# Half of the second layer norm's tiles of groups 0 to 5 from ScalarE to GpSimd in a fused convolution and mixture-of-experts kernel

## What was changed

In groups 0 to 5 (`EARLY = 6`) GpSimd writes tiles 2 and 3 of `xc` with a `tensor_scalar` (times `rstd`, plus `nmr`), and ScalarE writes tiles 0 and 1 only. GpSimd's piece `pool_norm` stands in turn 16 n - 65, ahead of its other pieces of that turn, among them `fix_corner` of group n + 2 (lead 97). `turn_x` waits for both engines, and the wait ahead of the reuse of `nmr` counts ScalarE's halves anew. Groups 6 to 15 are as before.

```diff
+    EARLY = 6
...
+        xc2_pool = sem("xc2_pool")
...
+        def scalar_halves(groups):
+
+            return 2 * groups - min(max(groups, 0), EARLY)
+
...
             def mean_root(n):
                 g.wait_ge(rstd2, n + 1)
                 g.wait_ge(nmean_ready, n + 1)
-                wait_from_one(g, xc2_ready, 2 * (n - 1))
+                wait_from_one(g, xc2_ready, scalar_halves(n - 1))
                 g.tensor_tensor(nmr[:, n % 2, 0:R], nmean[:, n % 2], rstd[:, n % 4, 0:R], ALU.mult).then_inc(nmr2, 1)
+
+            def pool_norm(n):
+                if n < EARLY:
+                    g.wait_ge(nmr2, n + 1)
+                    wait_from_one(g, t2_done, n - 1)
+                    for r in range(R // 2, R):
+                        ins = g.tensor_scalar(xc[:, n % 2, r, 0:C - 1], x1[:, n, r, 0:C - 1], rstd[:, n % 4, r:r + 1],
+                                              nmr[:, n % 2, r:r + 1], ALU.mult, ALU.add)
+                    ins.then_inc(xc2_pool, 1)
...
-            pieces = ((minus_mean, MINUS), (mean_root, MEAN_ROOT), (share_sum, SHARE_SUM), (residual, RESIDUAL), (fix_corner, FIX), (spread, SPREAD), (spread_sum, SPREAD_SUM),
+            pieces = ((minus_mean, MINUS), (mean_root, MEAN_ROOT), (pool_norm, NORM_A), (share_sum, SHARE_SUM), (residual, RESIDUAL), (fix_corner, FIX), (spread, SPREAD), (spread_sum, SPREAD_SUM),
                       (final, FINAL))
...
             def second_norm(n):
-                normalise(n, R // 2, R)
+                if n >= EARLY:
+                    normalise(n, R // 2, R)
...
             def turn_x(n):
-                p.wait_ge(xc2_ready, 2 * n + 2)
+                p.wait_ge(xc2_ready, scalar_halves(n + 1))
+                p.wait_ge(xc2_pool, min(n + 1, EARLY))
```

## What the kernel has to compute

```python
# layer 0
x = x + conv(_ln_c(x), A, B, gate_A, gate_B, W_out, b_out, T=8)   # 7x7 taps, gates, a scan, h_final @ W_out + b_out
t = _to_tokens(x)                                                 # 128 channels per token
t = t + ffn(_ln_t(t), router_w, router_b, expert_w, expert_b)
...
def _ln_t(v, eps=1e-5):                 # over the channels of one token
    m = jnp.mean(v, axis=-1, keepdims=True)
    s = jnp.var(v, axis=-1, keepdims=True)
    return (v - m) / jnp.sqrt(s + eps)
...
def ffn(x, router_w, router_b, expert_w, expert_b):   # E = 8 experts, K = 2
    router_probs = jax.nn.softmax(x @ router_w + router_b, axis=-1)
    top_p, top_i = jax.lax.top_k(router_probs, K)
    top_p = top_p / jnp.sum(top_p, axis=-1, keepdims=True)
    expert_out = jnp.einsum('bnd,edc->bnec', x, expert_w) + expert_b
    gathered = jnp.take_along_axis(expert_out, top_i[..., None], axis=2)
    return jnp.einsum('bnk,bnkc->bnc', top_p, gathered)
```

## The kernel as it stood

| | |
|---|---|
| runs before | 266.30, 267.12, 267.78 us; median 267.12 us |
| profiled execution | 267.12 us, span of its slowest core 265.6 us (cores 263.4 to 265.6 us) |
| TensorE (PE) busy | 209.8 us, 79% of the span |
| VectorE (DVE) busy | 218.2 us, 82% |
| ScalarE (ACT) busy | 202.3 us, 76% |
| GpSimd (POOL) busy | 169.7 us, 64% |
| ScalarE's norm of the mixture, line 906 | 64 activations of 128x127, 28.8 us |
| the chain that ended last | 50% TensorE, 25% VectorE, 15% issue, 4% ScalarE, 1% GpSimd |

### Its profile

The page is one execution under the profiler, slowest core; times in us unless marked ns, Lnnn a source line. Parts: engine busy times, 40 slices in busy tenths (PEclk is TensorE's granted clock), DMA queues, the critical chain, the costliest instruction groups (busy, mean ns, idle before and its releaser), DMA issues.

```text
span 265.6 us, 8126 instructions; the slowest of 8 cores (263.4 to 265.6 us)
## 1 busy us (share of the span) xinstructions
PE 209.8 (79%) x1962; PEld 144.8 (55%) x1962; DVE 218.2 (82%) x901; ACT 202.3 (76%) x543; POOL 169.7 (64%) x364
## 2 busy tenths in 40 slices
PE   0005565777999999989789999999999997777881
PEld 0002122335999999657767666767666654433440
DVE  2688999986656674876789999999999999989775
ACT  2199979774267878767979988998989988766672
POOL 8933111638999644601235877897878787877883
PEclk9999868888999999999999999999999999999998
DMA  6935511289466764297000100111100111110012
GB/s 128 298 113 173 166 28 27 42 180 188 116 181 180 195 188 138 62 310 263 1 2 2 43 19 26 41 44 41 42 10 34 42 39 44 39 43 9 34 42 79
DMA packets 16628, 24.27 MB, mean 91 GB/s; under 512 B 7303, under 2 KB 8005, under 8 KB 16581
## 3 DMA queue, kind: packets, MB, share of 16 engines
q1 hardware_dynamic: 16581, 23.75, 31.7%
HBM read 19.02 MB, written 4.72 MB: 89 GB/s over the span
## 4 chain that ended last, share of the span: by engine, by line
PE 50%; DVE 25%; issue 15%; ACT 4%; DMA 3%; DVEq 1%; POOL 1%; SPq 0%; ACTq 0%; POOLq 0%
PE PS L1370 14%; PE PS L1444 8%; PE PS L1446 6%; PE PS L1445 6%; DVE stats L1037 5%; DVE work L1272 5%; PE PS L1398 4%; DMA hs<-xb 3%; PE PS L1407 2%; PE PS L1380 2%; DVE XN L1086 1%; DVE stats L1201 1%; DVE work L1145 1%; PE PS L1427 1%; PE PS L1429 1%
## 5 line engine op out<-in xcount | busy, mean ns | idle before, releaser
L888 ACT ACTIVATE work<-PS,wsel 128x128 f32<-128x128 f32 x256 | 79.0, 383 | 14.0 <-PE PS L1446 13.8
L1272 DVE SCALAR_TENSOR_TENSOR work<-PS,wsel,work 128x128 f32<-128x128 f32 x192 | 65.3, 341 | 8.3 <-PE PS L1446 2.2
L1444 PE MATMUL PS<-weh,XN 128*128 128x384 f16 (+1 forms) x128 | 44.9, 351 | 10.1 <-DVE work L1272 5.0
L1370 PE MATMUL PS<-toep,XN 128*128 128x112 f16 x768 | 43.8, 220 | 1.8 <-DVE XN L1086 1.6
L1446 PE MATMUL PS<-weh,XN 128*128 128x384 f16 (+1 forms) x128 | 45.0, 352 | 0.0
L1445 PE MATMUL PS<-wel,XN 128*128 128x384 f16 (+1 forms) x128 | 45.0, 351 | 0.0
L1370 PEld LDWEIGHTS PS<-toep,XN 128*128 128x128 f16 x768 | 43.3, 98 | 2.5 <-issue 2.3
L673 POOL TENSOR_TENSOR work<-work 128x512 f32<-128x512 f32 x31 | 39.5, 1274 | 3.2 <-ACT work L888 3.2
L906 ACT ACTIVATE work<-XN,nmr,rstd 128x127 f32<-128x127 f32 x64 | 28.8, 529 | 0.0
L1336 PE MATMUL PS<-XN,perm 128*128 128x512 f16 x36 | 17.8, 495 | 13.4 <-DVE XN L1081 8.2
L1444 PEld LDWEIGHTS PS<-weh,XN 128*128 128x128 f16 x128 | 12.4, 97 | 28.5 <-issue 23.8
(11 more groups left out here) (158 smaller groups left out, 540.2 us busy)
## 6 DMA issues: line engine op xcount, KB each, us to landing
toep<-tap_table SPq DMA_DIRECT2D x64, 128.0 KB, 3.2
hs<-xb SPq DMA_DIRECT2D x9, 512.0 KB, 6.8
XN<-xt SPq DMA_DIRECT2D x8, 512.0 KB, 10.2
y<-work SPq DMA_DIRECT2D x15, 256.0 KB, 2.0
raw<-expert_w SPq DMA_DIRECT2D x1, 512.0 KB
tap_table<-work SPq DMA_DIRECT2D x32, 16.0 KB
wlast<-expert_w SPq DMA_DIRECT2D x1, 448.0 KB
hs<-xb SPq DMA_DIRECT2D x1, 320.0 KB, 3.3
```

Source lines behind the costliest of these rows:

```text
L888: ins = a.activation(ys[:, r, e * C:(e + 1) * C], PY[2 * (r % 2) + 1][:, e * C:(e + 1) * C], ACT.Copy, scale=wsel[:, n % TD, r, DV + e:DV ...
L1272: v.scalar_tensor_tensor(out=acc[:, n % OD, r], in0=PY[2 * (r % 2)][:, e * C:(e + 1) * C], scalar=wsel[:, n % TD, r, e:e + 1], in1=acc[:, ...
L1370: ins = p.matmul(into[:, :, :, lo:hi], XN[:, c, xl, s * WB:s * WB + NBLK], taps[:, :, :, u:u + hi - lo, wl], start=t == 0, stop=t == len(t ...
L1444: p.matmul(bank, hi, wh[s], start=True, stop=False)
```

## Timing with the edit

Run time stayed within half a per cent, up by 0.26%.

| | before | changed |
|---|---|---|
| median | 266.85 us (12 runs, 266.29 to 267.78) | 267.51 us (12 runs, 266.93 to 267.83) |
| ratio | | 1.0026, 95% interval 1.0014 to 1.0038 |
| profiled execution, span of the slowest core | 265.6 us | 266.1 us |
| ScalarE busy, GpSimd busy | 202.3, 169.7 us | 198.4, 174.1 us |

The kernel became slower by 0.7 us, 0.26%. That is less than half a per cent, but clear of the measurement's spread. The question is why the mixture did not win from it.

A forecast was written before the change was run, and what follows sets the result against it. TensorE (9.92 of 10 us busy) and VectorE (9.64) were taken to bound the later pass, so only the run-up could pay. 0.8 gained less 0.4 gives 267.1 - 0.4 = 266.7 us, range 265.4 to 268.0.

The forecast's parts named there:

- Only a group of the run-up can pay, and only group 1 does.: Mixture from 121 us: only groups 0 to 3 can pay, since later TensorE sets the pace; gain counted for group 1.
- The shorter norm buys up to 0.8 us.: Group 1 in the run-up: ScalarE's four activations of 1.63 us become two of some 0.85, buying up to 0.8 us.
- GpSimd's two instructions take 1.15 us.: GpSimd's norm of a run-up group: two instructions of about 0.57 us each, by its like operation of the first stage.
- The corner fix of group 2 delays the projection by 0.4 us.: GpSimd's fix behind its new norm begins near 122.65, not 121.70; the projection goes from 122.58 to about 123.0.
- After group 1 VectorE has no wait in the run-up; the sum takes nothing for what comes behind.: Run-up after group 1: VectorE has no wait there; its 1.34 us idle from 128 to 138 us caps further gain.
- its way to a slower kernel: Fixes of groups 2 to 5 each hold back a projection by 0.4 us, VectorE gives nothing back: 268.7 us.
- The shift passes to the end nearly whole.: From the run-up to the kernel's end: TensorE's shift of 0.4 us passes on nearly whole, 267.1 to 266.7 us.
- GpSimd's work is otherwise free.: GpSimd's norm beside other engines: the prediction's sum charged only the delayed corner fix of group 2, 0.4 us.

## Review

### Why the prediction was wrong

The forecast was 0.4 us faster, as a gain of 0.8 us from ScalarE's shorter norm of group 1 less 0.4 us for the delayed corner fix of group 2. The kernel became 0.7 us slower. The time, 267.51 us, lay within the range of 265.4 to 268.0 us and within the half per cent, but on the other side of the kernel before (266.85 us).

**The main cause.** GpSimd's new norm stands in its queue, which runs strictly in the order written, ahead of the corner fix of a later group, a 0.2 us multiplication on the input of the projection with W_out; TensorE's projection waits for the fix, and VectorE's residual for the projection. That costs 0.8 us, as much as the relief of ScalarE gives. (The mixture is counted below from the first residual to the end, as the mean of the 8 cores.) With the two pieces swapped and nothing else changed, the mixture took 147.37 us instead of 148.18. With idle work of the same length put into the kernel before, group 4's residual came 13.74 us after the first with the work ahead of the fix and 12.89 us with it behind: 0.85 us for the order, without any change to ScalarE (0.64 us of it are left at the end on the seven cores whose clock stayed whole). With ScalarE's norm halved and GpSimd's left out the mixture took 146.96 us against 147.77 in the kernel before, a gain of 0.81 us. The sum of the change is -0.81 (relief) + 0.81 (order) + 0.41 (what the swapped order still lacks to the relief alone) = +0.41 us of mixture, inside the 0.4 to 1.0 us that the interval of the timed ratio allows.

**Step by step.**

- *Only a group of the run-up can pay, and only group 1 does.* Right. With GpSimd's norm in group 1 alone, the start of group 4 came 0.66 us earlier, 12.23 us after the first residual instead of 12.89, as with all of groups 0 to 3.
- *The shorter norm buys up to 0.8 us.* Right: VectorE's wait of 1.05 us for group 1's router matmuls fell to 0.39 in the changed kernel, and to 0.29 without GpSimd's norm.
- *GpSimd's two instructions take 1.15 us.* They took 0.92. The miss cost nothing. The operation of the first stage that the figure came from writes with a stride, this one does not; whether that makes the difference is not shown.
- *The corner fix of group 2 delays the projection by 0.4 us.* It did so by 0.51 us (6.50 instead of 6.00 us from the first residual to that of group 2). The estimate had the projection start 0.35 us after the fix, and it started 0.67 us after it (123.20 against 122.53), as TensorE waits for the fix ahead of the bias matmul already, which goes before the projection.
- *After group 1 VectorE has no wait in the run-up; the sum takes nothing for what comes behind.* **This is the step that failed.** It held for gains. For losses it did not: an engine without a wait has only so much slack ahead of each operand. The fix of group 4, behind the norm of group 2, came late enough that VectorE waited 0.23 us for a projection where it had waited for nothing. Against the kernel before, VectorE was 0.16 us early at group 1's router result and 0.15 us late at group 4's residual, so the second fix cost 0.31 us. The forecast had named this as its way to a slower kernel, at 0.4 us for each of the fixes of groups 2 to 5, and left it out of its sum; two of the four cost, 0.51 and 0.31 us. The fix of group 5 held TensorE up by 0.46 us and cost nothing, as VectorE was later still.
- *The shift passes to the end nearly whole.* It did in the changed kernel (0.34 us late at group 8, 0.41 at the end) and with the relief alone, but not in every kernel, as told below.
- *GpSimd's work is otherwise free.* The forecast had no term for it, and it costs. One more semaphore wait on TensorE goes with 0.10 us more ahead of group 1's transposes. In groups 4 and 5 VectorE's small operations with two SBUF operands (the one-hot pair, which marks the two experts of each token, and the experts' share) took longer beside GpSimd's norm: the stretch from group 4 to 8 grew by 0.20 us in the changed kernel, and was back at its length before (26.95 us) with the norm on GpSimd in groups 0 to 3 only. With the fix ahead of the norm, the five cores on which the operations were held up took 0.2 us longer for that stretch than the three on which they were not.

On the last point the Trainium skill, page "SBUF — State Buffer", section "Who interferes with whom", states that a VectorE instruction with two SBUF inputs contends with a GpSimd instruction that reads SBUF, while one with at most one does not, outside the two-port modes. The trace agrees: with idle work on GpSimd behind the fix the one-hot pair went from 0.28 to 0.52 us, and the weighing, with one input in PSUM, stayed at 0.34 us. Not every such overlap costs, though: on three cores of the kernel with the fix ahead of the norm the pair took 0.29 us beside the norm.

**What stays open.** The head start at group 8 does not always reach the end. It was kept whole with the relief alone (0.78 us at group 8, 0.81 at the end), but shrank from 0.67 to 0.35 us with the fix ahead of the norm and the norm moved in groups 0 to 3 only, and from 0.67 to 0.24 with group 1's norm alone moved, in the order of the change. The change acts nowhere in those last 100 us. Where part of it is lost the traces show, but not why: in both kernels with idle work GpSimd stops for 0.28 us ahead of one sum in the last 52 us, waiting for nothing that the profile shows, and all that follows is 0.3 us late; with the fix ahead in groups 0 to 3, ScalarE starts one tile some 0.28 us late after matmuls that are on time. The kernels differ in how many instructions these engines have run by then; whether that decides where they stop no run tests. The 0.43 us with group 1 alone, and the 0.12 us with the fix ahead in groups 0 to 5, are not traced. Partly for this the timed gain of the better orders is small or none: the ratio was 0.998 (0.997 to 1.000) for the fix ahead in groups 0 to 3, 0.999 (0.997 to 1.001) in groups 0 to 5, and 1.002 (1.000 to 1.004) for group 1 alone, slower by the slowest core although its mixture was 0.24 us shorter. The timed loss of 0.7 us is also more than the 0.41 us of the mixture, and the rest is not assigned.

### What to carry to other kernels

When work goes to an engine with spare time, look at what stands behind it in that engine's queue and who waits for that: here 0.9 us of norm ahead of a 0.2 us fix cost as much as the whole relief gave, and swapping the two took it back. A saturated engine caps gains but not losses: for each operand that the moved work delays, compare the delay with the slack ahead of its reader. And count the small prices of the move (a further wait, the other engine's two-operand instructions beside it): 0.10 and 0.16 us here, a third of the gain.

### What the hardware showed

- One more semaphore wait on TensorE, for work that had long been done, went with 0.10 us: from the end of ScalarE's norm of group 1 to its transposes it took 0.36 us in the four kernels with three waits there, and 0.46 to 0.47 us in the four with four, on all 8 cores of each.
- Two one-hot operations of VectorE, with both inputs in SBUF, took 0.52 us instead of 0.28 beside GpSimd's norm on some cores, and 0.29 us on others where the norm ran beside them too. The hold-up was thus less than the length of the 0.5 us instruction beside them, and it did not come with every overlap.
- GpSimd stopped for 0.28 us ahead of one sum on all 8 cores of two kernels, with no wait that the profile shows, and ran through at the same sum in the kernel before.
- On one core of the kernel with idle work ahead of the fix, the granted TensorE clock fell from full to half speed between 129.7 and 129.9 us, when the matmuls had just waited 0.38 us for the late fix of group 4. That core's residual of group 4 came 1.0 us later than on the other seven (14.73 against 13.74 us), where the clock stayed whole behind the same wait. The core's stretches (columns as above):

```profile
126.00:129.00 3.00, 2.11 (x26) 1.89 (x25) 1.69 (x5) 2.91 (x9) 1.04 (x4) 1.00 0.00 0
129.00:131.00 2.00, 1.62 (x9) 1.37 (x8) 1.87 (x14) 1.95 (x7) 0.75 (x4) 0.69 0.01 4
131.00:132.50 1.50, 1.50 (x9) 1.50 (x9) 0.38 (x1) 0.45 (x1) 1.29 (x4) 0.50 0.00 0
132.50:134.00 1.50, 1.50 (x21) 1.40 (x20) 1.47 (x15) 1.33 (x4) 0.20 (x1) 0.77 0.00 0
```

  Its eight matmuls of the projection took 1.91 us instead of 1.05. The level of 0.50 is 1.2 GHz of 2.4. It was one core of one execution, and that the wait brought the clock down is not shown. Since the metric is the slowest core, one such fall counts in full, while a mean over the cores shows an eighth of it.
